# Cross-attention: scores in fp32 on four row groups, one bank pair for the maxima, weighing one unit later

## What was changed

`scores` takes fp32 keys (`k_two`) and queries (`q_full`), two heads wide, on four groups of 32 rows, each into a bank of its own; the mask and the maximum are added by two more groups of fp32r matmuls. The low parts of keys and queries and their copies go. The maxima get one pair of banks, `mx`, of their own; the weighing keeps one bank, `p_w`, and `weigh(u - 1)` runs behind `scores(u)`. The queries' mask rows of batches 1 to 3 are made by GpSimd, `k_hi` of batch 0 too; the order of the opening, of the projections and of the last output projection is new. The core of the diff:

```diff
-        sc = [ctx.enter_context(nc.psum_tensor(f"sc{n}", [P, 2, 512], F32)) for n in range(2)]
-        p_w = [bank(f"p_w{n}") for n in range(2)]
-        p_k = p_w[1]
-        p_q = bank("p_q")
-        p_v = bank("p_v")
-        p_queries = (p_q, p_v, p_q, p_v)
+        sc = ctx.enter_context(nc.psum_tensor("sc", [P, PG, 512], F32))
+        mx = ctx.enter_context(nc.psum_tensor("mx", [P, 2, 512], F32))
+        p_w = bank("p_w")
+        p_x = bank("p_x")
+        p_queries = (p_x, p_w, p_x, p_x)
...
# GpSimd, ahead of rest
-            spread(k_hi[1][HALF[1], 0, :, :, :], kT_hi[0], HALF[1], 0).then_inc(s_k_first_too, 1)
-            spread_lo(0, 1)
-            mask_rows(0)
+            spread_hi(0, 1)
             mask_rows(1)
             spread_hi(1, 1)
-            spread_lo(1, 1)
...
# ScalarE
                 def copy_max(u):
                     act.wait_ge(s_max_turned, u + 1)
-                    for half in range(2):
-                        r = HALF[1 - half]
-                        last = act.activation(q_max[half][r, b % 2, g, :], sc[u % 2][r, 0, 0:S], ACT.Copy)
-                    last.then_inc(s_max_rows, 1)
+                    act.activation(neg_rows[u % 2][:, :], mx[:, 0, 0:S], ACT.Copy).then_inc(s_max_rows, 1)
...
                 for u in range(UNITS):
-                    if u == UNITS - 1:
-                        normalise_of(u - 1)
                     for kb in range(blocks):
                         exps(u, kb)
                     if u == 0:
-                        round_q(1)
-                    if u in MASK_AT:
-                        mask_rows(MASK_AT[u])
-                    if u in COPY_AT:
-                        copy_q(COPY_AT[u], 0)
-                    if u + 1 < UNITS:
+                        if blocks == 1:
+                            copy_q(1)
+                        round_k(blocks, 0, 1)
+                        if blocks == 1:
+                            copy_max(1)
+                    normalise_of(u - 2)
+                    if blocks > 1 or u == 0:
+                        guess_recip(u)
+                    elif u > 1:
+                        guess_recip(u - 1)
+                    if u + 1 < UNITS and (u or blocks > 1):
                         copy_max(u + 1)
-                    if u == 0:
-                        round_k(blocks, 0, 1)
+                    if u == V_AT:
+                        copy_v(blocks, 0, 1)
                     if u in Q_AT:
                         round_q(Q_AT[u])
-                    if u == V_AT:
-                        copy_v(blocks, 0, 1)
-                    if u < UNITS - 1:
-                        normalise_of(u - 1)
-                    guess_recip(u)
-                    if u in COPY_AT:
-                        copy_q(COPY_AT[u], 1)
+                        copy_q(Q_AT[u])
+                normalise_of(UNITS - 2)
+                if blocks == 1:
+                    guess_recip(UNITS - 1)
                 normalise(*divmod(EARLY[-1], QT))
...
# VectorE, ahead of rest: the first maximum now stands behind the look
+            two_heads(1, 0, 0)
             dve.wait_ge(s_look_in, 16)
             dve.tensor_reduce(least_row[:, :], m_look[:, :].bitcast(U16), AX.X, ALU.min).then_inc(s_look, 1)
-            first_max(0)
+            round_q_too(0)
             dve.wait_ge(s_look_turned, 1)
...
             dve.tensor_scalar(one_block[:, :], least_all[:, :], TRUE_PAIR, None, ALU.is_ge).then_inc(s_one_block, 1)
+            block_max(0, 1, 0)
...
                 for u in range(UNITS):
                     if u + 1 < UNITS:
                         maxima(u + 1)
                     if u == 0:
-                        rest_q(1)
-                        rest_k(blocks, 0, 1)
...
-                    if u >= 1:
+                        two_heads(blocks, 0, 1)
+                    for at, b, t in OUT_AT:
+                        if at == u - 1:
+                            residual(b, t)
+                    if blocks > 1:
+                        quotients(u, QT if u == UNITS - 1 else 1)
+                    elif u >= 1:
                         quotients(u - 1)
-                    if u - 1 in Q_AT:
-                        rest_q(Q_AT[u - 1])
-                    for at, b, t in OUT_AT:
-                        if at == u:
-                            residual(b, t)
+                for at, b, t in OUT_AT:
+                    if at == UNITS - 1:
+                        residual(b, t)
                 centre(*divmod(LATE[0], QT))
-                quotients(UNITS - 1, QT)
+                if blocks == 1:
+                    quotients(UNITS - 1, QT)
...
# TensorE
             def max_first(u):
...
+                if u:
+                    pe.wait_ge(s_max_rows, u)
...
                 def scores(u, kb):
...
+                        keys = k_two[:, b // PB, g * PB + b % PB, :, :]
+                        picked, masked = [twice] * 2, [q_mask[half][:, b, g, :] for half in range(2)]
+                    for c, r in enumerate(QUARTER):
+                        pe.matmul(sc[:, c, 0:S], keys[r, :, :], q_full[r, b, g, :], start=True, stop=False,
+                                  skip_group_check=True)
+                    for c in (0, 2, 1, 3):
+                        r = HALF[1 - c // 2]
+                        pe.matmul(sc[:, c, 0:S], picked[c // 2][r, :, :], masked[c // 2][r, :], start=False, stop=False,
+                                  skip_group_check=True)
+                    for c, r in enumerate(QUARTER):
+                        last = pe.matmul(sc[:, c, 0:S], pick[r, :, :], neg_rows[u % 2][r, :], start=False, stop=True,
+                                         skip_group_check=True)
+                        if c % 2:
+                            last.then_inc(s_scores, 1)
...
                 def weigh(u, kb):
...
-                        if u >= 2:
-                            pe.wait_ge(s_attn, u - 1)
+                        if u:
+                            pe.wait_ge(s_attn, u)
...
                 for u in range(UNITS):
                     scores(u, 0)
+                    if u == 0:
+                        max_scores(1)
+                        project_k(blocks, 0, 1)
...
+                    elif u > 1:
+                        weigh(u - 1, 0)
+                    if u + 1 < UNITS:
+                        turn_max(u + 1)
+                    if u == 0 and blocks == 1:
+                        weigh(0, 0)
                     if u == V_AT:
                         project_v(blocks, 0, 1)
                     if u in Q_AT:
-                        project_q(Q_AT[u])
+                        project_q(Q_AT[u], range(NG), len(projected(blocks)))
                     for at, b, t in OUT_AT:
-                        if at == u and (b, t) != AHEAD:
+                        if at == u and (at, t) != (UNITS - 1, QT - 1):
                             out_project(b, t)
-                    if u + 1 < UNITS:
-                        turn_max(u + 1)
-                    weigh(u, 0)
...
                     if u + 2 < UNITS:
                         max_scores(u + 2)
-                    elif u + 2 == UNITS:
-                        out_project(*AHEAD)
+                if blocks == 1:
+                    weigh(UNITS - 1, 0)
+                out_project(B - 2, QT - 1)
                 last_out_project()
```

More of the change, by code:

```diff
@@ L45, in build @@
     PQ = P // PG
+    QUARTER = [slice(c * PQ, (c + 1) * PQ) for c in range(PG)]
     PB = 2
@@ L187, in count @@
             return projected(blocks).index((n, p)) + 1
-        def value_bank(n, p):
-            return p_q if (n, p) == (0, PIECES - 1) else p_w[0]
         OUT_AT = [(3, 0, 0), (4, 0, 1), (5, 1, 0), (6, 1, 1), (7, 2, 0), (7, 2, 1)]
-        AHEAD = (2, 0)
-        Q_AT = {0: 2, 1: 3}
-        MASK_AT = {1: 2, 4: 3}
+        Q_AT = {1: 2, 2: 3}
         V_AT = 2
-        COPY_AT = {2: 2, 3: 3}
+        TWO = range(2)
         block = ctx.enter_context(nc.Block())
@@ L324, in spread_hi, with mask_rows @@
                 last.then_inc(s_k_hi, 1)
[L325 to L335, removed]
-                r = HALF[1 - half]
-                pool.wait_ge(s_mask[0], 32)
[L339 to L344, removed]
-            spread(k_hi[1][HALF[1], 0, :, :, :], kT_hi[0], HALF[1], 0).then_inc(s_k_first_too, 1)
-            pool.wait_ge(s_k_first_too, 1)
-            spread_lo(0, 1)
-            mask_rows(0)
+                pool.wait_ge(s_k_hi, b + 1)
+            def mask_rows(b):
+                pool.wait_ge(s_mask[0], 32)
+                for half in range(2):
+                    r = HALF[1 - half]
+                    last = pool.tensor_scalar(q_mask[half][r, b, :, :],
+                                              m_in[r, 0, b, :].unsqueeze(1).to_broadcast([BK, NG, S]), -BIG, None, ALU.mult)
+                last.then_inc(s_mask_too, 1)
+                pool.wait_ge(s_mask_too, b)
+            spread_hi(0, 1)
             mask_rows(1)
             spread_hi(1, 1)
-            spread_lo(1, 1)
```

(174 more changed lines are left out.)

233 lines of the change are left out of this document (95 added, 138 removed).

## The computation

```python
# B = 32, S = 256, D = 256, H = 16 heads of HD = 16; q = x, k = v = ctx_1024
qs, ks_, vs = heads(q @ wq), heads(k @ wk), heads(v @ wv)
scores = einsum("bhqd,bhkd->bhqk", qs, ks_) / sqrt(HD)
scores = where(mask, -inf, scores)     # all but the last 0 to 64 keys of a row are masked
attn = einsum("bhqk,bhkd->bhqd", softmax(scores), vs)
out = merge(attn) @ wo + q
out = (out - mean(out)) / sqrt(var(out) + 1e-5) * gamma + beta
```

## Baseline

| what | us |
| --- | --- |
| time, median of 3 runs | 65.27 (65.23 to 65.36) |
| the profiled execution: its own time, its span | 65.17, 63.2 (slowest core) |
| PE busy, DVE busy, ACT busy, POOL busy | 52.3, 47.5, 40.4, 36.6 |
| first scores start, last scores end (L893) | 16.97, 51.14 |
| one output projection on PE (L935) | 0.86 |
| one residual on VectorE, z to var_eps (L675 to L685) | 0.42 + 0.43 + 0.18 + 0.15 + 0.14 |
| quotients of one unit on VectorE (L657, L658, L665) | 0.42 + 0.42 + 0.44 |
| normalising one tile on ScalarE (L519) | 0.59 |

### One profiled run, no edit

How to read it: one execution, slowest core, us unless ns; L and a number is a source line. 1 busy time by engine, 2 the same in 40 slices (tenths; PEclk the granted TensorE clock), 3 DMA queues, 4 the chain that set the end, 5 groups by cost and what they waited for, 6 DMA issues and landing times.

```text
span 63.1 us, 1233 instructions; the slowest of 8 cores (62.2 to 63.2 us)
## 1 busy us (share of the span) xinstructions
PE 52.3 (83%) x381; PEld 41.0 (65%) x381; DVE 47.5 (75%) x107; ACT 40.4 (64%) x86; POOL 36.6 (58%) x58
## 2 busy tenths in 40 slices
PE   2999994799999999999995999899999999930000
PEld 2787972688996797696793794895976966600000
DVE  3688299957913999999999499599896899988000
ACT  4990243702888999999999999997669745300000
POOL 4778566999995019970029990391661898484000
PEclk9999999999999999999999999999999999997555
DMA  0878899999820000000000000002002002222400
GB/s 0 175 128 208 259 291 350 270 309 331 154 58 10 0 0 0 0 0 0 5 0 5 10 0 0 5 0 83 0 0 88 5 4 80 82 93 93 155 25 7
DMA packets 3772, 5.19 MB, mean 82 GB/s; under 512 B 432, under 2 KB 2224, under 8 KB 3760
## 3 DMA queue, kind: packets, MB, share of 16 engines
q1 hardware_dynamic: 3760, 5.05, 28.6%
HBM read 4.00 MB, written 1.05 MB: 80 GB/s over the span
## 4 chain that ended last, share of the span: by engine, by line
PE 52%; ACT 21%; DVE 11%; issue 6%; POOL 1%; DVEq 0%; POOLq 0%; ACTq 0%
PE sc L893 11%; PE sc L757 9%; PE p_w L919 8%; ACT probs L500 5%; PE sc L819 4%; PE p_v L935 4%; ACT q_mask L456 3%; PE p_q L935 3%; ACT q_max L490 3%; PE p_v L793 3%; PE p_w L769 3%; PE p_q L793 3%; ACT guess L510 2%; DVE k_hi L609 2%; ACT q_mask L435 2%
## 5 line engine op out<-in xcount | busy, mean ns | idle before, releaser
L313 POOL TENSOR_TENSOR k_hi<-kT_hi,head_rows 64x512 fp32r<-64x512 f32 x7 | 7.5, 1071 | 9.4 <-PE sc L893 8.2
L635 DVE TENSOR_REDUCE row_max<-sc 128x16 f32<-128x1024 f32 x7 | 8.6, 1225 | 1.8 <-PE sc L819 1.7
L500 ACT ACTIVATE probs<-sc 128x512 f32<-128x512 f32 x16 | 9.1, 593 | 1.2 <-PE sc L893 0.9
L313 POOL TENSOR_TENSOR k_lo<-kT_lo,head_rows 64x512 fp32r<-64x512 f32 x8 | 8.5, 1059 | 1.5 <-DVE kT_lo L588 1.0
L490 ACT ACTIVATE q_max<-sc 64x256 fp32r<-64x256 f32 x16 | 6.1, 379 | 4.4 <-PE sc L860 4.2
L757 PE MATMUL sc<-neg_max 128*128 128x256 f32 x16 | 6.4, 571 | 1.3 <-DVE neg_max L567 1.3
L819 PEld LDWEIGHTS sc<-k_hi,q_mask 128*128 128x128 f32 x32 | 4.3, 188 | 4.0 <-issue 2.7
L359 POOL TENSOR_TENSOR rstd<-var_eps,neg_half 128x1 f32<-128x1 f32 x6 | 3.3, 551 | 6.0 <-DVE var_eps L685 5.8
L893 PE MATMUL sc<-q_mask,k_hi 128*128 128x256 f32 x32 | 6.7, 292 | 0.0
L819 PE MATMUL sc<-k_hi,q_mask 128*128 128x256 f32 x32 | 5.8, 305 | 1.1 <-DVE q_mask L621 0.9
L893 PE MATMUL sc<-q_max,k_lo 128*128 128x256 f32 x32 | 6.4, 283 | 0.0
(11 more groups left out here) (88 smaller groups left out, 119.0 us busy)
## 6 DMA issues: line engine op xcount, KB each, us to landing
xT<-x_t SPq DMA_DIRECT2D x4, 256.0 KB, 6.4
x_in<-x SPq DMA_DIRECT2D x4, 256.0 KB, 7.5
out<-y SPq DMA_DIRECT2D x8, 128.0 KB, 2.6
cT<-ctx_t SPq DMA_DIRECT2D x2, 128.0 KB, 4.5
wk_sb<-wk SPq DMA_DIRECT2D x1, 256.0 KB, 4.0
wq_sb<-wq SPq DMA_DIRECT2D x1, 256.0 KB, 6.0
wv_sb<-wv SPq DMA_DIRECT2D x1, 256.0 KB, 6.7
wo_sb<-wo SPq DMA_DIRECT2D x1, 256.0 KB, 7.2
```

The source lines that it names most:

```text
L313: return pool.tensor_tensor(to, kT[r, :, b % PB, :].bitcast(F32).unsqueeze(2).to_broadcast([r.stop - r.start, NG, HH, BK]), head_rows[r, : ...
L500: last = act.activation(probs[u % 2][:, half * 2:half * 2 + 2, :], sc[u % 2][:, half, :].rearrange("p (c s) -> p c s", c=2), ACT.Exp, scal ...
L635: dve.tensor_reduce(row_max[u % 2][:, kb, :], sc[u % 2][:, :, :].rearrange("p h (r c) -> p (h r) c", c=BK), AX.X, ALU.max).then_inc(s_max_ ...
```

## Expected

The prediction took TensorE to set the order from unit 4 on, each unit becoming a 4.3 us ring through ScalarE and the maxima's single bank. Sum: 65.3 - 1 - 0.6 + 5.1 = 68.8 us, taken as 68.6, range 65.4 to 71.0.

## Timing with the edit

New time over old: 1.103, so slower.

The changed kernel takes 71.6 us (median of 10 runs, 71.4 to 72.45) against 65.22 us before: a ratio of 1.103, 95% interval 1.098 to 1.108, 6.4 us slower.

What follows compares the result with a forecast made beforehand.

Steps and rivals of the forecast that it cites:

- the end: From the last scores to the last quotients: 7.9 us instead of 2.8, so 5.1 us more.
- the gain in the units: All units together: about 1 us gained, with scores of 1.0 us instead of 1.44, 0.4 us saved per unit.
- the turns that ScalarE and TensorE take in unit 2: In unit 2, project_q(3) also waits for copy_v in the same bank, so both engines alternate; no size given.
- The ring through the single bank of the maxima: Per unit: 1.2 + 0.83 + 0.38 + 0.67 (maxima) + 1.0 (scores) + 0.2 of hops = 4.3 us.
- The 0.5 us that a normalising adds: A unit takes 4.9 us instead of 4.3 where a 0.6 us normalising stands in it.
- The opening: Start of the kernel: perhaps 0.6 us gained, since the first maximum is reduced behind the look.

## Afterwards

### Why the prediction was right in direction and too small

The forecast was 68.6 us (65.4 to 71.0), 3.3 us slower. The change made the kernel 6.4 us slower, 71.6 us, above the range.

**The main cause is the end, and that step held.** The change weighs a unit only behind the scores of the next one, has a single bank for it, and puts an output projection between the last weighing and the last quotients. The prediction added up what then stands between the last scores and the last quotients: exponentials, a normalising, the reciprocal and the quotients of unit 6, the weighing of unit 7, an output projection, its residual and a centring: 7.9 us (the terms add up to 7.8) for 2.8, 5.1 more. Measured: 7.6 us, 4.8 more (52.46 to 60.04, before 51.14 to 53.93), in that order in the trace, and the largest part of the 5.8 us between the two cores compared. With unit 6 weighed in its own unit again the last quotients started 2.2 us earlier and the kernel gained 1.4 us (ratio 1.0815 for 1.103). With the output projection put back too, and the values of unit 2 in another bank, the kernel gained 3.6 us, and from the start of the last scores to the last quotients it was 5.9 us instead of 9.0, before the change 4.6. The queue on VectorE is not the whole of it: with only the order on VectorE changed, the last quotients started 1.7 us earlier and no gain was seen, since GpSimd's work for tile (2,1) then stood ahead of the last `rstd` (a wait of 1.97 us).

**The step that failed is the gain in the units: "I estimate 1.0 us instead of 1.44, so 0.4 us saved per unit", and "about 1 us gained" for all units together, in which the turns that ScalarE and TensorE take in unit 2 had no price.** The units were to gain 1 us and lost 2.2 (34.2 to 36.4): a miss of 3.2 us, about the 3.0 us between forecast and result. Two terms account for about as much.

The first is the scores: 1.39 us a unit instead of 1.0. The estimate let all twelve matmuls overlap as the column groups of the weighing do. The trace shows three groups behind one another, 0.64, 0.43 and 0.32 us. Without the mask group the scores took 0.76 us, 0.63 us less, and the kernel gained 3.1 us; in proportion the missing 0.39 us are worth 1.9 us, an estimate from that run. The maximum's group costs 0.12 us right behind the fp32 group and 0.32 us behind the mask group; with the mask group moved to the end the scores took 1.19 us. So two groups of one row grouping overlapped, and the mask group on 64 rows between them cost that overlap, 0.2 us in this kernel. The Trainium skill, TensorEngine Tiling (Array Packing), section Key Properties, says that changing the tiling mode drains TensorE; the 1.39 against 1.19 us agree with it. The change of type is not what parts the groups, as the mask and the maximum are both fp32r and overlapped by only 0.07 us (51.64 + 0.50 to 52.07). But the mask group also writes a bank from other rows than its neighbours (bank 0 from rows 64 to 127 instead of 0 to 31), and no run separates this from the grouping.

The second is unit 2. "ScalarE and TensorE take turns" at a shared bank was named rightly and put into the sum without a number: unit 2 took 7.3 us for 4.2 before, with 1.2 us of waiting for the copies of the values and 2.0 us of a query projection that stood in unit 1 before. All of the loss in the units lies ahead of unit 3 (17.0 us for 14.4); behind it 0.4 us were gained (19.4 for 19.8), where shorter scores would have gained more. With the values in another bank unit 2 took 6.0 us and the kernel gained 1.7 us.

**The ring through the single bank of the maxima came near partly by luck.** The prediction had the maxima of a unit wait for a copy that ScalarE makes behind its exponentials and a reciprocal, and put a unit at 4.3 us by this ring. Unit 4 takes 4.43 us, but TensorE is at work for all of it save 0.10 us: with scores of 1.39 us its own work (1.39 + 1.00 + 0.37 + 0.86 + 0.71) is as long as the ring. With scores of 0.76 us unit 4 took 3.8 us, shorter than the 4.3 - 0.24 = 4.06 that the ring would have left. So the scores were counted too short and the rest of the ring too long, and the two errors nearly cancel. The 0.5 us that a normalising adds are there (unit 5: 41.92 to 46.84, 4.9 us).

**The opening** gained 0.9 us on core 3 and 0.1 to 1.0 us on the cores 1 to 7, where 0.6 was said; why was not tried.

With the late weighing of unit 6, the shared bank of unit 2 and the place of the output projection all undone, the kernel still took 1.048 of the time before. On core 3 (65.3 us for 63.2) it is 34.1 us from the first scores to the start of the last, 32.4 before, and 5.9 us from there to the last quotients, 4.6 before; the opening gives 0.8 us back. What makes these two stretches longer was not taken apart further.

### What to carry to other kernels

A stage that is shifted by one unit can cost most at the last unit, as here (4.8 of 5.8 us): write down what stands between the last main operation and the end on every engine, ahead of looking at the steady state. In this kernel a split of TensorE into row groups saved only where matmuls of one grouping stood side by side; price each group as a stretch of its own unless a trace shows the overlap. A bank that two producers share made their readers take turns, which the sums of busy time do not show: a wait that is named needs a number in the sum.

### What the runs showed of the hardware

Four fp32 products on 32 rows each (eight matmul records, 256 columns) took 0.64 us together, where four full-array fp32 records of an output projection take 0.86 us: 0.08 against 0.215 us each. The fp32r groups gained less: four on 64 rows took 0.43 us, and four on 32 rows took 0.32 us behind these, 0.107 and 0.08 us each, against 0.12 us on the full array (twelve in 1.44 us); right behind the fp32 group of 32 rows the same four cost 0.12 us. On VectorE an operation on 128x2 elements that started 0.05 us behind a GpSimd operation on a 128x256 tile took 0.69 us and ended 0.02 us behind it (61.60 and 61.58), against 0.17 us in the changed kernel, where the GpSimd operation was at its end.
